# Seeding the gate banks of an LSTM recurrence for two steps at a time

## The chip, the cores and the metric

One core of a Trainium2 chip runs the whole program. The metric is device time in microseconds (us) of one launch. The engines named below are PE (TensorE matmul), PEld (its weight loads), DVE (VectorE), ACT (ScalarE), POOL (GpSimd) and SP (the queue that issues the stores).

## The reference, cut to what matters

An attention block is followed by an LSTM over 512 positions for a batch of 8 sequences, hidden width 256, and by a routed feed-forward over 8 experts. Nothing but the recurrence and what runs beside it is touched.

```
xW = einsum('ntd,dg->ntg', x, Wx) + b
def step(carry, xw_t):
    prev_h, prev_c = carry
    a = xw_t + prev_h @ Wh                  # 4 gates of 256
    i, f, o = sigmoid(a[:, :256]), sigmoid(a[:, 256:512]), sigmoid(a[:, 512:768])
    g = tanh(a[:, 768:])
    next_c = f * prev_c + i * g
    next_h = o * tanh(next_c)
    return (next_h, next_c), next_h
```

## The kernel before, in words

Gates stand on partitions, in the order f, g, i, o of two groups of 128 each (groups 0 and 1 are f, 2 and 3 are g, 4 and 5 are i, 6 and 7 are o); the batch of 8 is the moving dimension. Each gate has a PSUM bank: `f_ps`, `g_ps`, `i_ps`, `o_ps`. All products are of f16 halves: a weight is `whh` + `whl`, a hidden state is a high and a low f16 part in the ring `hs`. The part of the gates that comes from x, the share, is made 16 steps (one sub-block, `SB`) ahead and kept as two f16 halves in `now[:, par, step, group, 2 * B]`.

One step T (i is T modulo 16) goes through the engines in this order:

- PE, `step`: puts the shares into the banks by products with a 128x128 identity. `put_share_halves` (L1379 to L1383) makes one matmul for `i_ps`, with the high and the low half side by side; `put_share` (L1372 to L1377) makes two matmuls, high then low, for each of `g_ps`, `f_ps` and `o_ps`. The first matmul of a bank has start=True. The puts wait for the readers of the bank in step T-1: `update_ready` (all of the last step's addends and the candidate), `tanh_done`, `cell_kept`, `o_done`.
- PE then waits for `hi_ready` and runs 32 matmuls before the g gate is full: f low weights (4), i low weights (4), g low weights (4), a wait for `lo_ready`, i high weights on both halves of h (`high_halves`, 4, then `i_full`), f high weights (8, then `f_full`), g high weights (8, then `g_full`). Behind them come the two o puts and 12 o products (`o_full`), and then `side`.
- `side` (L1446) is PE's other work of the step: the router's six small products at i = 0, the two f32 transposes of x1 into `rx_ps` (`turn_x1`) at i = `TURN_AT` = 14, up to two matmuls of 512 columns of the previous sub-block's experts (`expert_pair`, seven of them over four steps, so one where i % 4 is 3 and two else), and the share products of the next sub-block, so many as the list `SHARES` says.
- ACT: sigmoid of f (L1537), of i (L1540, from the sum that DVE made), tanh of g (L1543), sigmoid of o (L1546), tanh of the new cell (L1549), a copy of the cell (L1550), then its own side work: taking shares out (L1515), and after the transposes the copy of x1 into `acc` (L1524), which tells `acc_init`.
- DVE: adds the two halves of i (L1699), multiplies f by the old cell (L1704), waits for all three addends and makes the new cell with a scan (L1707), then the high half of h (L1711, `hi_ready`), h (L1713) and the low half (L1715, `lo_ready`), then the experts' sums (L1690).
- POOL splits shares and x into halves and gathers x1 for the transposes (`xt`); SP stores `acc`.

Each engine runs its queue in the order written; only semaphores tie them. The loop is written out in full, 32 sub-blocks of 16 steps.

Of the kernel before, what the change touches and what calls it, by code (L numbers as in the profile page):

```python
# [9 lines left out]
ALU = mybir.AluOpType  # L10
ACT = mybir.ActivationFunctionType
AX = mybir.AxisListType

P = 128
B, L, D = 8, 512, 256
# [1182 lines left out]
SB = 16  # L1198
SUBS = L // SB
TURN = 2 * SB  # L1200
RING = TURN
UP = 16.0
# [1 line left out]
CHUNK = 512  # L1204
STORES = 24
GATE_STEPS = 11
TURN_AT = 14
SHARES = [0, 3, 3, 6, 3, 3, 3, 6, 3, 3, 3, 6, 3, 3, 0, 0]
OWN, SPAN, APART = 3 * B, 9 * B, 4 * B
HALF = D // 2  # L1210

# [25 lines left out]
def recurrence(nc, ahead, x1, out):  # L1238
# [16 lines left out]
    with ExitStack() as ctx:  # L1255
# [40 lines left out]
        factors = g_ps[:, 448:448 + 2 * PAIR].rearrange("p (n x) -> p n x", n=2)  # L1296
        cells = f_ps[:, 384:384 + 2 * PAIR].rearrange("p (n x) -> p n x", n=2)

        def gate_columns(bank, n):

            own = bank[:, OWN:OWN + SPAN * n].rearrange("p (g x) -> p g x", g=n)[:, :, 0:2 * APART]
            return own.rearrange("p g (s x) -> p g s x", s=2)[:, :, :, 0:B]

        def other(a, n):
# [6 lines left out]
        def halves(a):  # L1311
            return a.rearrange("p (k n) -> p k n", k=KD)

        def cand_of(p):

            return factors[:, p, :].rearrange("p (k n s) -> p k n s", k=KD, s=2)[:, :, :, 1]

        def turns(eng, body):

            for u in range(SUBS // 2):  # L1320
                body(u, first=(u == 0), last=(u == SUBS // 2 - 1))

        def share_step(n):

# [22 lines left out]

        @block.tensor
        def _(pe):
            def products(bank, w, part, slot, g0, g1, stop):  # L1350

                first = max(slot - 3, 0)
                for g in range(g0, g1):
                    at = OWN + SPAN * (g - g0) - B * (slot - first)
                    for k in range(KD):
                        mm = pe.matmul(bank[:, at:at + 4 * B], w[:, k, g * P:(g + 1) * P],  # L1356
                                       hs[:, k, part, first * B:(first + 4) * B], start=False, stop=stop,
                                       skip_group_check=True)
                return mm

            def high_halves(bank, slot, g0, g1):

                first = slot - slot % 2
                for g in range(g0, g1):
                    at = OWN + SPAN * (g - g0) - B * (slot - first)
                    out = bank[:, at:at + 2 * APART].rearrange("p (s n) -> p s n", s=2)[:, :, 0:2 * B]
                    for k in range(KD):
                        mm = pe.matmul(out, whh[:, k, g * P:(g + 1) * P], hs[:, k, :, first * B:(first + 2) * B],  # L1368
                                       start=False, stop=True, skip_group_check=True)
                return mm  # L1370

            def put_share(par, i, bank, a, z):  # L1372

                for part in range(2):
                    pe.matmul(gate_columns(bank, z - a)[:, :, 0, :], ident16[:, :],  # L1375
                              now[:, par, i, a:z, part * B:(part + 1) * B], start=(part == 0), stop=False,
                              skip_group_check=True)  # L1377

            def put_share_halves(par, i, bank, a, z):  # L1379

                pe.matmul(gate_columns(bank, z - a), ident16[:, :],  # L1381
                          now[:, par, i, a:z, :].rearrange("p g (s b) -> p g s b", s=2), start=True, stop=False,
                          skip_group_check=True)  # L1383

            def share_term(sub, n):

# [59 lines left out]
            def side(sub, par, i, routing, sharing):  # L1446
                m = sub - 1
                if routing and i == 0:
                    if isinstance(sub, int) and sub == 1:
                        pe.wait_ge(experts_in, 48)  # L1450
                    route(m, par)
                if i == TURN_AT and sub < SUBS:
                    turn_x1(sub)
                if routing:
                    expert_pair(m, par, i // 4, 2 * (i % 4), min(2 * (i % 4) + 2, 7))
                if sharing:
                    for n in range(6 * GC):
                        if share_step(n) == i:
                            share_term(sub + 1, n)

            def step(sub, par, i, routing, sharing):
                T, slot = SB * sub + i, (SB * par + i - 1) % RING
                if i == 0:
                    pe.wait_ge(now_done, GC * sub + GC)
                pe.wait_ge(update_ready, 3 * T + 3)
                put_share_halves(par, i, i_ps, 4, 6)
                if T == 0:
                    pe.wait_ge(clear, 2)
                else:
                    pe.wait_ge(tanh_done, T)  # L1470
                put_share(par, i, g_ps, 2, 4)
                if T:
                    pe.wait_ge(cell_kept, T)
                put_share(par, i, f_ps, 0, 2)
                pe.wait_ge(hi_ready, T + 1)
                products(f_ps, whl, 0, slot, 0, 2, False)
                products(i_ps, whl, 0, slot, 4, 6, False)
                products(g_ps, whl, 0, slot, 2, 4, False)
                pe.wait_ge(lo_ready, T + 1)
                high_halves(i_ps, slot, 4, 6).then_inc(i_full, 1)  # L1480
                products(f_ps, whh, 0, slot, 0, 2, False)
                products(f_ps, whh, 1, slot, 0, 2, True).then_inc(f_full, 1)
                products(g_ps, whh, 0, slot, 2, 4, False)
                products(g_ps, whh, 1, slot, 2, 4, True).then_inc(g_full, 1)
                pe.wait_ge(o_done, T + 1)
                put_share(par, i, o_ps, 6, 8)
                products(o_ps, whl, 0, slot, 6, 8, False)
                products(o_ps, whh, 0, slot, 6, 8, False)
                products(o_ps, whh, 1, slot, 6, 8, True).then_inc(o_full, 1)
                side(sub, par, i, routing, sharing)  # L1490

            def body(u, first=False, last=False):
# [12 lines left out]
        def _(act):  # L1505
# [12 lines left out]
            def side(u, par, i, routing, sharing):  # L1518
                sub = 2 * u + par
                m = sub - 1  # L1520
                if i == TURN_AT and sub < SUBS:
                    act.wait_ge(xt_full, sub + 1)
                    act.wait_ge(out_sent[1 - par], 16 * u + 16)
                    act.copy(acc[:, 1 - par, :], rx_ps[:, 0:D]).then_inc(acc_init, 1)  # L1524
                if routing and i == 1:
                    act.wait_ge(gate_step, GATE_STEPS * m + 3)
                    act.activation(sig_p[:, :], zexp[:, :], ACT.Sigmoid).then_inc(sig_done, 1)
                    act.activation(sig_n[:, :], zexp[:, :], ACT.Sigmoid, scale=-1.0).then_inc(sig_done, 1)
                if sharing:
                    for c in range(GC):  # L1530
                        if share_step(6 * c + 5) == i:
                            take_share(sub + 1, c)

            def step(u, par, i, routing, sharing):
                T, p = SB * (2 * u + par) + i, i % 2
                act.wait_ge(f_full, T + 1)
                act.activation(halves(f[:, p, :]), gate_columns(f_ps, 2)[:, :, 0, :], ACT.Sigmoid, scale=1.0 / UP  # L1537
                               ).then_inc(f_done, 1)
                act.wait_ge(i_added, T + 1)
                act.activation(other(addends[:, p, :], 0), pre_i, ACT.Sigmoid, scale=1.0 / UP  # L1540
                               ).then_inc(update_ready, 1)
                act.wait_ge(g_full, T + 1)
                act.activation(cand_of(p), gate_columns(g_ps, 2)[:, :, 0, :], ACT.Tanh,  # L1543
                               scale=0.5 / UP).then_inc(update_ready, 1)
                act.wait_ge(o_full, T + 1)
                act.activation(halves(o[:, p, :]), gate_columns(o_ps, 2)[:, :, 0, :], ACT.Sigmoid, scale=1.0 / UP  # L1546
                               ).then_inc(o_done, 1)
                act.wait_ge(cell_done, T + 1)
                act.activation(tc[:, p, :], cell_of(p), ACT.Tanh).then_inc(tanh_done, 1)  # L1549
                act.copy(old[:, p, :], cell_of(p)).then_inc(cell_kept, 1)  # L1550
                side(u, par, i, routing, sharing)
# [80 lines left out]
        def _(dve):  # L1632
# [63 lines left out]
            def step(sub, par, i, routing, adding):  # L1696
                T, p, slot = SB * sub + i, i % 2, SB * par + i
                dve.wait_ge(i_full, T + 1)
                dve.tensor_reduce(halves(pre_i), gate_columns(i_ps, 2).rearrange("p g s b -> p g b s"), AX.X, ALU.add  # L1699
                                  ).then_inc(i_added, 1)  # L1700
                if T == 0:
                    dve.wait_ge(clear, 2)
# [165 lines left out]
```

## Time and profile before

| | |
|---|---|
| median of 3 runs | 2637.37 us (2631.76, 2637.37, 2637.8) |
| the profiled execution | 2637.94 us |
| its span | 2636.1 us, so 1.84 us lie around the span |
| granted TensorE clock, mean | 0.998 of full |
| busy share of the span | PE 98%, PEld 85%, DVE 69%, ACT 53%, POOL 25% |
| the recurrence | first L1711 at 1646.5 us, last at 2623.6 us |

Busy PE time counts overlapped matmuls from start to end, so 98% does not say that PE had no room.

### The profile page before, as it was taken

How to read it: one execution, taken by the hardware profiler on the slowest of the kernel's cores; microseconds unless marked ns; L12 is line 12 of the kernel's file. 1: busy time of each engine (PE TensorE's matmuls, PEld its weight loads, DVE VectorE, ACT ScalarE, POOL GpSimd, SP SyncE). 2: the span in 40 equal slices, each digit the busy share in tenths (PEclk: the TensorE clock that was granted, in tenths of full speed). 3: DMA queues.
4: the chain of work that ended last, by engine and by line, in shares of the span. 5: the costliest groups of instructions: out<-in, count | busy, mean ns of one | idle time of the engine just before them, and what ended most of it. 6: DMA issues, size and time to landing. Idle time of an engine off the chain costs nothing. (4 is left out here: it accounts for less than half of the span.)

```text
span 2636.1 us, 95876 instructions
## 1 busy us (share of the span) xinstructions
PE 2588.9 (98%) x37206; PEld 2245.8 (85%) x37206; DVE 1826.7 (69%) x6081; ACT 1409.9 (53%) x5238; POOL 652.9 (25%) x1009
## 2 busy tenths in 40 slices
PE   7999999999999999999999998999999999999999
PEld 6888888878888888788888887888888888888887
DVE  6676677757666666666666666677777777777776
ACT  4555555555555555555555555455555555555453
POOL 0142234512222222122222222222222222222220
PEclk9999999999999999999999999999999999999999
DMA  5443344246554555455545554000000000000000
GB/s 178 145 135 128 128 147 151 100 163 200 179 175 158 196 178 179 133 192 181 179 149 195 178 179 154 4 10 9 8 8 8 8 9 10 8 8 8 8 8 12
DMA packets 129628, 277.30 MB, mean 105 GB/s; under 512 B 17958, under 2 KB 45862, under 8 KB 123144
## 3 DMA queue, kind: packets, MB, share of 16 engines
q1 hardware_dynamic: 124584, 253.27, 29.5%
q0 software_dynamic: 3584, 14.70, 1.4%
q8 instruction: 255, 4.18, 0.7%
q10 hardware_dynamic: 1088, 4.19, 0.4%
q14 instruction: 117, 0.96, 0.1%
HBM read 173.55 MB, written 98.57 MB: 103 GB/s over the span
## 5 line engine op out<-in xcount | busy, mean ns | idle before, releaser
L1067 POOL TENSOR_TENSOR prob<-prob,rinv 128x512 f32<-128x512 f32 x256 | 259.6, 1040 | 817.8 <-DVE rinv L1113 816.0
L1537 ACT ACTIVATE f_ps<-f_ps 128x16 f32<-128x16 f32 x512 | 86.0, 168 | 350.0 <-PE f_ps L1356 350.0
L1003 ACT ACTIVATE prob<-prob,nmax 128x512 f32<-128x512 f32 x256 | 184.5, 721 | 162.3 <-DVE nmax L1105 162.3
L1120 DVE COPY dist<-dist_ps 128x320 f32<-128x320 f32 x256 | 124.9, 488 | 121.4 <-PE dist_ps L819 120.9
L1583 POOL TENSOR_TENSOR now<-share,now 128x128 f16<-128x128 f32 x248 | 106.0, 427 | 343.7 <-DVE hs L1715 203.2
L1356 PE MATMUL f_ps<-hs,whh 128*128 128x32 f16 x4096 | 180.0, 176 | 0.0
L1356 PE MATMUL g_ps<-hs,whh 128*128 128x32 f16 x4096 | 179.7, 176 | 0.0
L1356 PE MATMUL o_ps<-hs,whh 128*128 128x32 f16 x4096 | 179.7, 176 | 0.0
L1690 DVE SCALAR_TENSOR_TENSOR acc<-ffn_ps,pick,acc 128x128 f32<-128x128 f32 x512 | 173.7, 341 | 1.8 <-PE ffn_ps L1442 1.6
L1105 DVE CUSTOM_DVE_ANT_0 prob<-bank,prob 128x512 f32<-128x512 f32 x256 | 169.8, 685 | 2.5 <-DMA prob<-skew 1.6
L1442 PE MATMUL ffn_ps<-weh,hs 128*128 128x512 f16 x512 | 171.0, 377 | 0.0
L1011 ACT COPY dist<-dist_ps 128x320 f32<-128x320 f32 x256 | 108.6, 424 | 112.1 <-PE dist_ps L819 109.8
L819 PE MATMUL bank<-part,wh 128*128 128x512 f32 x512 | 165.0, 403 | 0.4 <-DVE rel_l L1087 0.4
L497 DVE TENSOR_TENSOR h_lo<-gelu,h_hi 128x512 fp32r<-128x512 f32 x192 | 139.5, 765 | 37.1 <-ACT h_hi L365 36.6
L819 PE MATMUL dist_ps<-rel_h,qp_h 128*128 128x320 f32 x512 | 160.1, 313 | 3.4 <-DVE dist L1120 1.6
L1704 DVE TENSOR_TENSOR addends<-f_ps,old_cell 128x16 f32<-128x16 f32 x512 | 89.7, 175 | 103.1 <-ACT f_ps L1537 103.0
L1087 DVE TENSOR_TENSOR pt_l<-bank,pt_h 128x512 fp32r<-128x512 f32 x256 | 158.4, 680 | 0.5 <-ACT pt_h L988 0.5
L819 PE MATMUL dist_ps<-rel_h,qp_l 128*128 128x320 f32 x512 | 158.1, 309 | 0.0
L819 PE MATMUL dist_ps<-rel_l,qp_h 128*128 128x320 f32 x512 | 158.1, 309 | 0.0
L1711 DVE TENSOR_TENSOR hs<-out_gate,o_ps 128x16 f16<-128x16 f32 x512 | 87.5, 171 | 100.7 <-ACT o_ps L1549 96.5
L362 ACT ACTIVATE gelu<-h_ps,bias 128x512 f32<-128x512 f32 x192 | 132.2, 689 | 37.6 <-DVE h_lo L497 18.8
L336 PE MATMUL y_ps<-h_hi,w2h 128*128 128x512 f32 x384 | 150.4, 392 | 0.0
(248 smaller groups left out, 8597.1 us busy)
## 6 DMA issues: line engine op xcount, KB each, us to landing
skew<-dist SPq DMA_DIRECT2D x256, 320.0 KB, 2.8
prob<-skew SPq DMA_DIRECT2D x256, 256.0 KB, 3.0
raw<-in_w_dram SPq DMA_DIRECT2D x46, 1024.0 KB, 5.1
part<-context SPq DMA_DIRECT2D x34, 1024.0 KB, 5.3
context<-split POOLq DMA_DIRECT2D x8, 1024.0 KB, 5.0
raw_w<-in_wqkvo_dram SPq DMA_DIRECT2D x5, 1024.0 KB, 7.6
x_raw<-in_xT_dram SPq DMA_DIRECT2D x9, 512.0 KB, 5.4
x<-in_xT_dram ACTq DMA_DIRECT2D x4, 1024.0 KB, 11.1
```

Source lines behind the costliest of these rows:

```text
L336: mm = pe.matmul(y_ps[oc][:, :], w2[:, c, oc * P:(oc + 1) * P], h[:, c, :], start=(c == 0 and n == 0), stop=(c == KH - 1 and n == 2))
L362: act.activation(g[:, oc % GELUS, :], h_ps[oc % GELUS][:, :], ACT.Gelu_apprx_tanh, bias=bias[:, at, oc:oc + 1]).then_inc(gelu_done, 1)
L497: dve.tensor_tensor(h_lo[:, oc, :], g[:, oc % GELUS, :], h_hi[:, oc, :].bitcast(F32), ALU.subtract).then_inc(lo_done, 1)
L819: mm = pe.matmul(out, a, x, start=start and i == 0, stop=stop and i == len(terms) - 1)
L1003: act.activation(prob[:, i, :], prob[:, i, :], ACT.Exp, scale=-1.0, bias=nmax[:, i:i + 1], accum_out=total[:, i:i + 1]).then_inc(exp_done, 1)
L1067: pool.tensor_tensor(prob[:, i, :], prob[:, i, :], rinv[:, i:i + 1].to_broadcast([P, L]), ALU.mult).then_inc(prob_done, 1)
L1087: dve.tensor_tensor(lo, view(banks[BANK[name]][:, :]), hi.bitcast(F32), ALU.subtract).then_inc(freed, 1)
L1105: dve.tensor_tensor_reduce(out=prob[:, i, :], in0=banks[BANK[f"s{slot}.{q}"]][:, :], in1=prob[:, i, :], scale=-1.0, scalar=3.0e38, op0=ALU ...
L1120: dve.tensor_copy(dist[:, q, HALF_WIN:WIN], dist_ps[1][:, 0:HALF_WIN]).then_inc(dist_right, 1)
L1356: mm = pe.matmul(bank[:, at:at + 4 * B], w[:, k, g * P:(g + 1) * P], hs[:, k, part, first * B:(first + 4) * B], start=False, stop=stop, sk ...
L1442: mm = pe.matmul(bank[:, :], hidden(par, part, k), w[:, k, cols], start=False, stop=(n == 6))
L1690: dve.scalar_tensor_tensor(out=acc[:, buf, cols], in0=ffn_ps[n // 4 % 2][:, (e % 2) * D + HALF * half: (e % 2) * D + HALF * (half + 1)], s ...
```

## The change

The bank of each gate gets a second region, `NEXT` = 22 * B = 176 columns behind the first. Odd steps use it and even steps the first. The shares of steps i and i + 1 are put at once, in even steps only: `put_shares` makes two matmuls of 32 columns (2 steps, 2 groups, 8 each) for g, for f and for o, where `put_share` made two of 16 columns in every step; `put_share_halves` makes two matmuls in even steps, one for each step. Odd steps make no puts, and wait neither for `update_ready`, `tanh_done` nor `o_done` on PE; `cell_kept` is waited for in every step. So a pair of steps has 8 puts where it had 14.

Two of the four g products with low weights (group 3) go behind `f_full`, and the two f products of group 0 with high weights and the high half of h go ahead of the wait for `lo_ready`. Twelve matmuls still stand ahead of `lo_ready`, 16 ahead of `i_full` and 32 ahead of `g_full`; ahead of `f_full` stand 22 where 24 stood.

The transposes of x1 move from the side work of step 14 to that of step 15, but for the last sub-block, where they stay at 14.

```diff
-TURN_AT = 14
+NEXT = 22 * B
...
-        def gate_columns(bank, n):
+        def gate_columns(bank, n, p):
-            own = bank[:, OWN:OWN + SPAN * n].rearrange("p (g x) -> p g x", g=n)[:, :, 0:2 * APART]
+            at = OWN + NEXT * p
+            own = bank[:, at:at + SPAN * n].rearrange("p (g x) -> p g x", g=n)[:, :, 0:2 * APART]
...
+        def turn_step(sub):
+            return SB - 1 if sub < SUBS - 1 else SB - 2
...
-            def products(bank, w, part, slot, g0, g1, stop):
+            def products(bank, p, w, part, slot, g0, g1, stop, skip=0):
...
-                    at = OWN + SPAN * (g - g0) - B * (slot - first)
+                    at = OWN + NEXT * p + SPAN * (g - g0 + skip) - B * (slot - first)
...
-            def put_share(par, i, bank, a, z):
+            def put_shares(par, i, bank, a, z):
+                both = bank[:, OWN:OWN + 2 * NEXT].rearrange("p (t x) -> p t x", t=2)[:, :, 0:SPAN * (z - a)]
+                out = both.rearrange("p t (g x) -> p t g x", g=z - a)[:, :, :, 0:B]
                 for part in range(2):
-                    pe.matmul(gate_columns(bank, z - a)[:, :, 0, :], ident16[:, :],
-                              now[:, par, i, a:z, part * B:(part + 1) * B], start=(part == 0), stop=False,
-                              skip_group_check=True)
+                    pe.matmul(out, ident16[:, :], now[:, par, i:i + 2, a:z, part * B:(part + 1) * B],
+                              start=(part == 0), stop=False, skip_group_check=True)
             def put_share_halves(par, i, bank, a, z):
-                pe.matmul(gate_columns(bank, z - a), ident16[:, :],
-                          now[:, par, i, a:z, :].rearrange("p g (s b) -> p g s b", s=2), start=True, stop=False,
-                          skip_group_check=True)
+                for p in range(2):
+                    pe.matmul(gate_columns(bank, z - a, p), ident16[:, :],
+                              now[:, par, i + p, a:z, :].rearrange("p g (s b) -> p g s b", s=2), start=(p == 0),
+                              stop=False, skip_group_check=True)
...
-                if i == TURN_AT and sub < SUBS:
+                if sub < SUBS and i == turn_step(sub):
                     turn_x1(sub)
...
-                pe.wait_ge(update_ready, 3 * T + 3)
-                put_share_halves(par, i, i_ps, 4, 6)
-                if T == 0:
-                    pe.wait_ge(clear, 2)
-                else:
-                    pe.wait_ge(tanh_done, T)
-                put_share(par, i, g_ps, 2, 4)
+                if i % 2 == 0:
+                    pe.wait_ge(update_ready, 3 * T + 3)
+                    put_share_halves(par, i, i_ps, 4, 6)
+                    if T == 0:
+                        pe.wait_ge(clear, 2)
+                    else:
+                        pe.wait_ge(tanh_done, T)
+                    put_shares(par, i, g_ps, 2, 4)
                 if T:
                     pe.wait_ge(cell_kept, T)
-                put_share(par, i, f_ps, 0, 2)
+                if i % 2 == 0:
+                    put_shares(par, i, f_ps, 0, 2)
                 pe.wait_ge(hi_ready, T + 1)
-                products(f_ps, whl, 0, slot, 0, 2, False)
-                products(i_ps, whl, 0, slot, 4, 6, False)
-                products(g_ps, whl, 0, slot, 2, 4, False)
+                products(f_ps, i % 2, whl, 0, slot, 0, 2, False)
+                products(i_ps, i % 2, whl, 0, slot, 4, 6, False)
+                products(g_ps, i % 2, whl, 0, slot, 2, 3, False)
+                products(f_ps, i % 2, whh, 0, slot, 0, 1, False)
                 pe.wait_ge(lo_ready, T + 1)
-                high_halves(i_ps, slot, 4, 6).then_inc(i_full, 1)
-                products(f_ps, whh, 0, slot, 0, 2, False)
-                products(f_ps, whh, 1, slot, 0, 2, True).then_inc(f_full, 1)
-                products(g_ps, whh, 0, slot, 2, 4, False)
-                products(g_ps, whh, 1, slot, 2, 4, True).then_inc(g_full, 1)
-                pe.wait_ge(o_done, T + 1)
-                put_share(par, i, o_ps, 6, 8)
+                high_halves(i_ps, i % 2, slot, 4, 6).then_inc(i_full, 1)
+                products(f_ps, i % 2, whh, 0, slot, 1, 2, False, 1)
+                products(f_ps, i % 2, whh, 1, slot, 0, 2, True).then_inc(f_full, 1)
+                products(g_ps, i % 2, whl, 0, slot, 3, 4, False, 1)
+                products(g_ps, i % 2, whh, 0, slot, 2, 4, False)
+                products(g_ps, i % 2, whh, 1, slot, 2, 4, True).then_inc(g_full, 1)
+                if i % 2 == 0:
+                    pe.wait_ge(o_done, T + 1)
+                    put_shares(par, i, o_ps, 6, 8)
...
```

The readers on ACT and DVE only get the region's number p = i % 2 passed to `gate_columns`, and ACT's copy L1524 moves with the transposes.

## Rows read from the trace of the kernel before

**Rows 1.** The page: the granted TensorE clock in 40 slices, tenths of full.
```profile
PEclk9999999999999999999999999999999999999999
```

**Rows 2.** Waits, 1700 to 2600 us: who waited for whom, us in total, times, longest.
```profile
DVE addends L1704 <- ACT f_ps L1537: 94.7, 470, 0.2
```

**Rows 3.** Timeline of step 9: start us, us, instruction, xcount [idle before].
```profile
2305.08 0.35 PE L1356 MATMUL g_ps<-hs,whh 128*128 128x32 f16 x8
2305.26 0.17 ACT L1537 ACTIVATE f_ps<-f_ps 128x16 f32<-128x16 f32 x1 [0.38 <-PE f_ps L1356]
2305.28 0.19 PE L1375 MATMUL o_ps<-now,ident 128*128 128x16 f16 x2
...
2305.46 0.17 ACT L1543 ACTIVATE g_ps<-g_ps 128x16 f32<-128x16 f32 x1
2305.47 0.17 DVE L1704 TENSOR_TENSOR addends<-f_ps,old_cell 128x16 f32<-128x16 f32 x1 [0.20 <-ACT f_ps L1537]
2305.63 0.59 PE L1442 MATMUL ffn_ps<-weh,hs 128*128 128x512 f16 x2
2305.68 0.23 DVE L1707 TENSOR_TENSOR_SCAN f_ps<-g_ps,addends 128x32 f32<-128x32 f32 x1
2305.81 0.18 ACT L1546 ACTIVATE out_gate<-o_ps 128x16 f32<-128x16 f32 x1 [0.18 <-PE o_ps L1356]
2305.94 0.17 ACT L1549 ACTIVATE o_ps<-f_ps 128x16 f32<-128x16 f32 x1
...
2306.06 0.27 PE L1402 MATMUL rx_ps<-xs_h,wxh 128*128 128x128 f16 x2
2306.14 0.17 DVE L1711 TENSOR_TENSOR hs<-out_gate,o_ps 128x16 f16<-128x16 f32 x1 [0.23 <-ACT o_ps L1549]
...
2306.22 0.18 PE L1381 MATMUL i_ps<-now,ident 128*128 128x32 f16 x1
...
2306.25 0.20 PE L1375 MATMUL g_ps<-now,ident 128*128 128x16 f16 x2
...
2306.37 0.27 PE L1356 MATMUL f_ps<-hs,whl 128*128 128x32 f16 x4
```

**Rows 4.** Groups by line on DVE, 1645 to 2636 us: busy us, mean ns | idle before.
```profile
L1707 DVE TENSOR_TENSOR_SCAN f_ps<-g_ps,addends 128x32 f32<-128x32 f32 x512 | 118.4, 231 | 17.7
...
L1704 DVE TENSOR_TENSOR addends<-f_ps,old_cell 128x16 f32<-128x16 f32 x512 | 89.7, 175 | 103.1 <-ACT f_ps L1537 103.0
```

**Rows 5.** Timeline of the one step whose sum for i came late.
```profile
2007.07 0.18 ACT L1540 ACTIVATE addends<-i_ps 128x16 f32<-128x16 f32 x1
...
2007.14 0.18 ACT L1543 ACTIVATE g_ps<-g_ps 128x16 f32<-128x16 f32 x1
...
2007.36 0.23 DVE L1707 TENSOR_TENSOR_SCAN f_ps<-g_ps,addends 128x32 f32<-128x32 f32 x1
```

**Rows 6.** Timeline of DVE: h written at the end of three steps.
```profile
2287.05 0.17 DVE L1711 TENSOR_TENSOR hs<-out_gate,o_ps 128x16 f16<-128x16 f32 x1 [0.23 <-ACT o_ps L1549]
...
2315.68 0.17 DVE L1711 TENSOR_TENSOR hs<-out_gate,o_ps 128x16 f16<-128x16 f32 x1 [0.23 <-ACT o_ps L1549]
...
2317.65 0.17 DVE L1711 TENSOR_TENSOR hs<-out_gate,o_ps 128x16 f16<-128x16 f32 x1 [0.23 <-ACT o_ps L1549]
```

**Rows 7.** Timeline of PE: the side work of steps 14 and 15.
```profile
2315.17 0.42 PE L1429 MATMUL rx_ps<-ident,xt 128*128 128x128 f32 x2
2315.42 0.38 PE L1442 MATMUL ffn_ps<-weh,hs 128*128 128x512 f16 x1
...
2315.98 0.25 PE L1356 MATMUL f_ps<-hs,whl 128*128 128x32 f16 x4
...
2317.13 0.38 PE L1442 MATMUL ffn_ps<-wel,hs 128*128 128x512 f16 x1
2317.35 0.18 PE L1381 MATMUL i_ps<-now,ident 128*128 128x32 f16 x1
2317.67 0.21 PE L1375 MATMUL g_ps<-now,ident 128*128 128x16 f16 x2
```

More of the change, by code:

```diff
@@ L1359, in products, with high_halves @@
                 return mm
-            def high_halves(bank, slot, g0, g1):
+            def high_halves(bank, p, slot, g0, g1):
                 first = slot - slot % 2
                 for g in range(g0, g1):
-                    at = OWN + SPAN * (g - g0) - B * (slot - first)
+                    at = OWN + NEXT * p + SPAN * (g - g0) - B * (slot - first)
                     out = bank[:, at:at + 2 * APART].rearrange("p (s n) -> p s n", s=2)[:, :, 0:2 * B]
@@ L1485, in step @@
-                pe.wait_ge(o_done, T + 1)
-                put_share(par, i, o_ps, 6, 8)
-                products(o_ps, whl, 0, slot, 6, 8, False)
-                products(o_ps, whh, 0, slot, 6, 8, False)
-                products(o_ps, whh, 1, slot, 6, 8, True).then_inc(o_full, 1)
+                high_halves(i_ps, i % 2, slot, 4, 6).then_inc(i_full, 1)
+                products(f_ps, i % 2, whh, 0, slot, 1, 2, False, 1)
+                products(f_ps, i % 2, whh, 1, slot, 0, 2, True).then_inc(f_full, 1)
@@ new lines, in step @@
+                products(g_ps, i % 2, whl, 0, slot, 3, 4, False, 1)
[4 more added lines that the diff above has]
+                    put_shares(par, i, o_ps, 6, 8)
+                products(o_ps, i % 2, whl, 0, slot, 6, 8, False)
+                products(o_ps, i % 2, whh, 0, slot, 6, 8, False)
+                products(o_ps, i % 2, whh, 1, slot, 6, 8, True).then_inc(o_full, 1)
@@ L1520, in side @@
                 m = sub - 1
-                if i == TURN_AT and sub < SUBS:
+                if sub < SUBS and i == turn_step(sub):
                     act.wait_ge(xt_full, sub + 1)
@@ L1536, in step @@
                 act.wait_ge(f_full, T + 1)
-                act.activation(halves(f[:, p, :]), gate_columns(f_ps, 2)[:, :, 0, :], ACT.Sigmoid, scale=1.0 / UP
+                act.activation(halves(f[:, p, :]), gate_columns(f_ps, 2, p)[:, :, 0, :], ACT.Sigmoid, scale=1.0 / UP
                                ).then_inc(f_done, 1)
@@ L1542, in step @@
                 act.wait_ge(g_full, T + 1)
-                act.activation(cand_of(p), gate_columns(g_ps, 2)[:, :, 0, :], ACT.Tanh,
+                act.activation(cand_of(p), gate_columns(g_ps, 2, p)[:, :, 0, :], ACT.Tanh,
                                scale=0.5 / UP).then_inc(update_ready, 1)
                 act.wait_ge(o_full, T + 1)
-                act.activation(halves(o[:, p, :]), gate_columns(o_ps, 2)[:, :, 0, :], ACT.Sigmoid, scale=1.0 / UP
+                act.activation(halves(o[:, p, :]), gate_columns(o_ps, 2, p)[:, :, 0, :], ACT.Sigmoid, scale=1.0 / UP
                                ).then_inc(o_done, 1)
@@ L1698, in step @@
                 dve.wait_ge(i_full, T + 1)
-                dve.tensor_reduce(halves(pre_i), gate_columns(i_ps, 2).rearrange("p g s b -> p g b s"), AX.X, ALU.add
+                dve.tensor_reduce(halves(pre_i), gate_columns(i_ps, 2, p).rearrange("p g s b -> p g b s"), AX.X, ALU.add
                                   ).then_inc(i_added, 1)
```

## The prediction

> **What bounds the kernel now.** I read the page first. The granted clock is full in all 40 slices [rows 1], so nothing below is a matter of the clock. The change touches only the recurrence, so I went to the waits of that stretch: DVE's multiplication of f by the old cell waits for ACT's sigmoid of f in every step [rows 2]. Waits between ACT, DVE and PE like this one, a fifth of a us each, say that a chain of small operations sets the pace, not the amount of PE's work. The timeline of one step shows the chain [rows 3]. The links of step 9: 32 matmuls, eight of which take 0.20 us (2305.08 to 2305.28), so 0.025 each; ACT's sigmoid of f and tanh of g, which start 0.20 apart, as their banks are full eight matmuls apart; the scan at 2305.68; the tanh of the cell at 2305.94; the write of h at 2306.14; PE's first product of step 10 at 2306.37, 0.06 after that write has ended. A step is as long as one write of h lies behind the other.
>
> How even this is the writes of h tell [rows 6]. From 2287.05 to 2315.68 lie 15 steps, 28.63 us, or 1.909 each. The sixteenth, to 2317.65, takes 1.97: 0.06 more. So there are two kinds of step, and the change has a part for each.
>
> **Which of two legs releases the scan.** The scan waits for f times the old cell and for g. Both legs end within a hundredth of a us of each other, so I work the gap out from means. Counted from the start of ACT's sigmoid of f: the f leg is this sigmoid, the hand to DVE, 175 ns of L1704 and the hand from DVE to itself, which is the scan's idle time, 17.7 us over 512 = 34.6 ns [rows 4]. The g leg is 200 ns, an ACT operation of the same length (0.17 in both rows) and the same hand from ACT to DVE [rows 3]. The equal parts cancel: 175 + 34.6 - 200 = 9.6 ns by which the f leg is the later. One step shows the scan released by g: there the candidate starts at 2007.14, takes 0.18, and the scan starts at 2007.36, 0.03 to 0.04 after its end [rows 5]. So the hand from ACT to DVE is about 34 ns too, and no slower release is hidden behind the f leg.
>
> **The change part by part.**
>
> The order of products. 22 matmuls stand ahead of `f_full` where 24 stood, and 32 ahead of `g_full` as before. The f leg starts 2 x 25 = 50 ns earlier and ends 40 ns ahead of the g leg, which stays where it is. The scan starts 9.6 ns earlier, and what comes behind it follows at once if the tanh of the cell can. It starts 0.13 after the sigmoid of o [rows 3]; ACT starts its next operation 0.07 to 0.08 after one of the same kind (sigmoid of i, then tanh of g [rows 5]), so 0.12 is enough. The wait for `lo_ready` stays behind 12 matmuls. The sum for i has its bank full behind 16 as before. Result: 511 steps by 9.6 ns = -4.9 us. The bounds of this term are 0, if something that I do not see holds the scan, and 40 + 10 = 50 ns a step if g too were earlier, which the count of 32 excludes.
>
> The puts. In an ordinary step they lie under the wait for h: the i put starts at 2306.22, the g puts 0.03 later and the four puts of g and f 0.025 apart, so the queue is free at 2306.35, and the first product starts at 2306.37 [rows 3]. Taking them away from odd steps gives nothing while h is the later. What it gives is room, and an even step needs some: six puts where five stood. Price of a put of 32 columns in four runs of 8: the i put already has this form, 0.03 to its successor [rows 3], against 0.025 for the 16 columns of the others. I take 30 ns, the nearest row; the bounds are 25 and 53, the spacing of 128 columns (three from 2306.06 to 2306.22 [rows 3]). The place with the least room is the one shown: two expert matmuls and three share products stand ahead of step 10. Room now: 0.02, and some 14 ns more because the first of four products behind a wait takes 0.27 for the four and in a stream 0.25 [rows 3, 7], which a late queue would save: 0.03. Then: the o puts of the odd step before are gone, +50; six puts of 30 for 130 before, -50; the shorter step, -10. The room is 20 ns then, and the limit for a put is (180 + 20) / 6 = 33 ns. An odd step gains 130 of room, less 10 for the wider o puts ahead of it. Result: 0. The waits that are left out in odd steps had ended long before; the even steps wait for what they waited for, with nothing new queued behind. Even steps put their o shares before the o products, and `o_full` is 10 ns later there, under the 0.05 that separate ACT's earliest start from the tanh.
>
> The transposes. They take 0.25 (2315.17 to 2315.42), with two expert matmuls behind them of 0.21 each, and the f product starts at 2315.98, 0.13 after h has been written and not 0.06 [rows 6, 7]: PE is late, and the step is 0.06 longer. Side work of step 15 is one expert matmul (2317.13, the next put at 2317.35), and then PE idles till h at 2317.65 plus 0.17 [rows 6, 7]. From 2317.13: 0.25 + 0.22 + 0.18 for six puts, -0.05 for the o puts, ends at 2317.73, and the product is not due before 2317.65 + 0.17 + 0.06 - 0.01 = 2317.87. So 0.14 of room, and the lateness is gone. Finer, 1.966 - 1.909 = 57 ns by 31 sub-blocks (the first has no expert matmuls beside them) = -1.8 us. What moves along: ACT's copy into `acc` now stands at the start of step 0, which has no share to take out; in a step that has one ACT still idles 0.38 ahead of its sigmoid of f [rows 3], and the copy, of twice the columns, has that for cover; the router's products at step 0 wait for it but come 1.2 us into the step; POOL's gather for the next transposes is at step 5; no DMA is issued elsewhere. If that cover failed, step 0 would be late by what was won.
>
> **Sum.** -4.9 - 1.8 = -6.7 us. The profiled execution has 2637.94, of which the span is 2636.1: 2631.3 for it. The median of the three runs is 0.57 lower: 2630.7 us, -0.25%.
>
> **The rivals.**
>
> (a) Wide puts are dear. A put into four runs in two regions costs near the upper bound. At 53 ns: 6 x 53 - 200 = 118 ns late into each of steps 2, 6, 10 and 14, and 68 into 4, 8 and 12 (the side work ahead of them is one 512-column matmul of 215 less and three share products of 160 more, say 50 less), so 676 ns by 31 = 21 us, less 6.7: 2652. It turns into a loss from about 42 ns a put. The Trainium skill (PSUM — Partial Sum Buffer, Specifications (TRN2)) speaks for this one: "any non-contiguous AP slows matmuls significantly". By that rule the sum would be this rival's. The i put's 30 ns speak against it: it has four runs as well [rows 3]. What no row has is the stride of 176 columns between regions. 7% for a loss over 0.3%, 4% for a part of it that leaves no change.
>
> (b) The scan doesn't move, because another event stands just behind the f leg. Only the transposes count: 2635.6. Against it speaks the step of rows 5, for it the fact that a hundredth of a us is the size of the matter. 13%.
>
> (c) The transposes stay late, now into step 0: -4.9 alone, 2632.5. The room of 0.14 speaks against. 4%.
>
> (d) Odd steps start sooner. PE's first product behind a wait costs 14 ns more than in a stream; with no puts ahead of it the queue is empty, and if this surcharge fell away in 256 steps, 3.6 us more would be won: 2627.1. Against: after a long idle time the surcharge is there too, as two g puts take 0.21 at 2317.67 and two o puts in a stream 0.19 [rows 3, 7]. 8%.
>
> **How the numbers follow.** A change of 0.3% (8 us) is about what a measurement of this kernel can tell from none; the three runs of before lie 6 us apart. The forecast case has 64% and its own range is 2627.5 to 2633.5, the run's scatter included; a third of it lies beyond 0.3%. Faster by over 0.3%: 0.64 x 0.35 + 0.08 = 0.30. Slower: 0.07. Within: 0.63. The range of 8 in 10 goes from 2625.5, below (d), to 2637, above (b).
>
> **What would show it.** The step from write of h to write of h falls from 1.909 to about 1.899, even and odd alike; the scan starts 0.03 after the tanh of g has ended, and 0.07 after L1704; no step of 1.97 is left, at 14 or at 0; PE idles longer before odd steps. Wrong would be: even steps longer than odd ones (a), the scan's idle time still at 34.6 ns (b), a late step 0 (c), odd steps shorter (d), or a granted clock below full in the recurrence.

## The result, and the profile after

| | before | after |
|---|---|---|
| median, us | 2637.59 (6 runs, 2631.76 to 2645.03) | 2650.77 (6 runs, 2646.83 to 2656.37) |
| time after / time before | | 1.0050, 95% interval 1.0035 to 1.0064 |
| profiled execution, us | 2637.94, span 2636.1 | 2653.82, span 2652.0 |

The kernel is 13 us slower; the forecast was 2630.7, 7 us faster. The interval lies above 1.003, so "slower by over 0.3%", which had 7%, is what happened.

The page after shows that the clock is no part of it. The granted clock is at 9 tenths or more in all 40 slices, as in [rows 1], and its mean is 0.997 of full where it was 0.998.

```profile
span 2652.0 us, 93060 instructions
...
PEclk9999999999999999999999999999999999999999
```

I read the length of the recurrence from the line that writes h, first and last start of 512. Before, they lie at 1646.5 and 2623.6, 977.1 apart; the row after has 988.7. So 11.5 us of the difference lies in the recurrence (977.11 and 988.65 by the starts to a hundredth). The other 4 us of the two profiled spans lie ahead of it (the first write at 1646.5 and at 1650.8), where the change touches nothing. In the other traces below, with the same work ahead of it, the first write comes anywhere from 1646.4 to 1656.0. So the length of the recurrence tells more of the change than the total does.

```profile
L1723 DVE TENSOR_TENSOR hs<-out_gate,o_ps x512: 170/170/172, 1650.8 to 2639.5; 128x16 f16<-128x16 f32 x171
```

Next the single steps, as in [rows 6]: the timeline of DVE after, writes of h at the end of steps 0 to 3 of one sub-block.

```profile
2300.95 0.17 DVE L1723 TENSOR_TENSOR hs<-out_gate,o_ps 128x16 f16<-128x16 f32 x1
...
2302.92 0.17 DVE L1723 TENSOR_TENSOR hs<-out_gate,o_ps 128x16 f16<-128x16 f32 x1
...
2304.82 0.17 DVE L1723 TENSOR_TENSOR hs<-out_gate,o_ps 128x16 f16<-128x16 f32 x1
...
2306.79 0.17 DVE L1723 TENSOR_TENSOR hs<-out_gate,o_ps 128x16 f16<-128x16 f32 x1 [0.18 <-ACT o_ps L1561]
```

Step 2 takes 1.90: that is the forecast. Steps 1 and 3 take 1.97. Over the whole recurrence the even steps have 1.897 to 1.898 and the odd ones 1.970 to 1.972 on average, against 1.909 before. In this and in every later trace up to 14 single steps are longer than the rest for other causes, which stay open (here two, of 2.04 and 1.93); the step lengths given below are those of the rest. The sum: 256 odd steps by +62 ns are +15.9, 255 even steps by -11.5 are -2.9, and the transposes give -1.8; together +11.2 of the 11.5.

What is longer in an odd step? The timeline after, between the write of h and the first products, of step 1 and then of step 2:

```profile
2300.83 0.18 ACT L1562 COPY old_cell<-f_ps 128x16 f32<-128x16 f32 x1
...
2301.23 0.18 PEld L1361 LDWEIGHTS f_ps<-hs,whl 128*128 128x128 f16 x4 [0.54 <-ACT old_cell L1562]
2301.26 0.25 PE L1361 MATMUL f_ps<-hs,whl 128*128 128x32 f16 x4
...
2302.79 0.27 PE L1409 MATMUL share_ps<-xs_h,wxh 128*128 128x128 f16 x2
2302.90 0.22 PE L1409 MATMUL share_ps<-xs_h,wxl 128*128 128x128 f16 x1
...
2302.96 0.20 PE L1388 MATMUL i_ps<-now,ident 128*128 128x32 f16 x2
...
2303.01 0.20 PE L1382 MATMUL g_ps<-now,ident 128*128 128x32 f16 x2
...
2303.06 0.20 PE L1382 MATMUL f_ps<-now,ident 128*128 128x32 f16 x2
...
2303.14 0.27 PE L1361 MATMUL f_ps<-hs,whl 128*128 128x32 f16 x4
```

In step 2, with six puts ahead of it, the first f product starts 0.05 after the end of the write of h (2302.92 + 0.17), where it was 0.06 before. In step 1, with no puts ahead of it and no weights loaded for half a us (PEld idle for 0.54), it starts 0.14 after that end (2300.95 + 0.17). The label of this idle time deserves distrust: it names ACT's copy of the cell, which ended at 2301.01, 0.22 before the weights were loaded. The waits after, 1700 to 2600 us, put the same label on 233 such steps.

```profile
ACT f_ps L1549 <- PE f_ps L1361: 309.9, 466, 1.0
...
PEld f_ps L1361 <- ACT old_cell L1562: 71.9, 233, 0.7
```

```profile
L1484 PEldq EVENT_SEMAPHORE  x256: 51/51/51, 1651.0 to 2637.7; - x128
...
L1484 PEldq EVENT_SEMAPHORE  x1: 51/51/51, 2301.2 to 2301.2; - x1
```

These are 256 instructions of 51 ns, one for each odd step, and the kernel before has none at its line of this wait (L1475) or of the other (L1473). The two waits, for `cell_kept` and for `hi_ready`, used to have a put between them, so each had a matmul to stand on. In odd steps the put is gone and both fall on the first f product. One of them, the second written, is carried by a semaphore instruction of its own, and that one begins only once h has been written (2301.12); the weights are loaded behind it (2301.23). That is how the traces read; the experiments test it.

### The profile page after: what moved, and what is told of

It is laid out like the page before. It is cut to its first block and busy times, and to the rows that moved or that the text cites. A ratio compares the mean times of both kernels' runs of the same rounds, so it can differ in the third digit from the quotient of the medians.

```text
span 2652.0 us, 93060 instructions
## 1 busy us (share of the span) xinstructions
PE 2582.6 (97%) x35670; PEld 2202.0 (83%) x35670; DVE 1824.7 (69%) x6081; ACT 1443.0 (54%) x5238; POOL 652.8 (25%) x1009
## 5 line engine op out<-in xcount | busy, mean ns | idle before, releaser
L1361 PE MATMUL f_ps<-hs,whh 128*128 128x32 f16 x4096 | 231.5, 176 | 0.0
L1361 PE MATMUL g_ps<-hs,whl 128*128 128x32 f16 x2048 | 205.9, 176 | 0.0
L1361 PEld LDWEIGHTS f_ps<-hs,whh 128*128 128x128 f16 x4096 | 175.0, 96 | 0.0
L1361 PEld LDWEIGHTS f_ps<-hs,whl 128*128 128x128 f16 x2048 | 88.0, 96 | 84.6 <-ACT old_cell L1562 84.5
L1361 PE MATMUL f_ps<-hs,whl 128*128 128x32 f16 x2048 | 132.2, 178 | 25.9 <-DVE hs L1723 12.4
```

## The experiments

Four theories of the odd steps. **A:** the wait written second gets an instruction of its own, which costs some 75 ns if that wait is the late one, and nothing if it is the one satisfied long before. **A2:** any two waits on one matmul cost this, in either order. **B:** an odd step is late because PE's queue was empty and idle before it. **C:** the second region of the banks makes products or readers slower. Intervals are for time over the time of the kernel before, 95%.

**The two waits swapped, in odd steps of the changed kernel (e1_swapped).**

```diff
-                if T:
-                    pe.wait_ge(cell_kept, T)
                 if i % 2 == 0:
+                    if T:
+                        pe.wait_ge(cell_kept, T)
                     put_shares(par, i, f_ps, 0, 2)
                 pe.wait_ge(hi_ready, T + 1)
+                if i % 2:
+                    pe.wait_ge(cell_kept, T)
```

> The changed kernel with one pair of lines exchanged: in odd steps PE waits for hi_ready first and for cell_kept second, instead of the other way round. Theory A (two waits in a row on one matmul: the second is carried out by a separate semaphore instruction, and only behind it may the weight load start; 75 ns in each of 256 odd steps): now the separate instruction waits for something long done and h is waited for by the weight load itself, so odd steps fall from 1.972 to about 1.897 us and the time by 256 x 75 ns = 19 us, to about 2631.5. Theory A2 (any pair of waits costs, whatever the order): odd steps stay at 1.972, time at 2650. Theory B (a product starts late because no put stands ahead of it and PE's queue is empty) and theory C (the second region of the banks is slow): 1.972 and 2650 too.

Measured: 2629.64 us (10 runs) against 2640.08 (25 runs), ratio 0.9974 (0.9956 to 0.9992). Its semaphore instructions by line:

```profile
L1486 PEldq EVENT_SEMAPHORE  x256: 51/51/51, 1648.3 to 2616.9; - x128
...
L1486 PEldq EVENT_SEMAPHORE  x1: 51/51/51, 2301.8 to 2301.8; - x1
```

The timeline around the second of these, between two writes of h:

```profile
2301.72 0.17 DVE L1725 TENSOR_TENSOR hs<-out_gate,o_ps 128x16 f16<-128x16 f32 x1 [0.23 <-ACT o_ps L1563]
...
2301.94 0.16 PEld L1361 LDWEIGHTS f_ps<-hs,whl 128*128 128x128 f16 x4
2301.94 0.27 PE L1361 MATMUL f_ps<-hs,whl 128*128 128x32 f16 x4
...
2303.61 0.17 DVE L1725 TENSOR_TENSOR hs<-out_gate,o_ps 128x16 f16<-128x16 f32 x1 [0.23 <-ACT o_ps L1563]
```

And the writes of h, by line over the run:

```profile
L1725 DVE TENSOR_TENSOR hs<-out_gate,o_ps x512: 170/171/172, 1648.2 to 2618.7; 128x16 f16<-128x16 f32 x171
```

The same 256 instructions are there, now with the line of `cell_kept`. In this step it starts at 2301.8, before h is complete (2301.89), and the first product starts 0.05 after h is. The step is 1.89 long and the recurrence 970.5. Two lines in another order are worth 18 us of it; 256 steps by 75 ns would be 19. No puts stand ahead of the odd steps here either, and the second region is used as before. A2, B and C all want the odd steps to stay slow: all three fall.

**The two waits apart: the low products of i go ahead of those of f (e2_apart).**

```diff
                 pe.wait_ge(hi_ready, T + 1)
-                products(f_ps, i % 2, whl, 0, slot, 0, 2, False)
                 products(i_ps, i % 2, whl, 0, slot, 4, 6, False)
+                if i % 2:
+                    pe.wait_ge(cell_kept, T)
+                products(f_ps, i % 2, whl, 0, slot, 0, 2, False)
```

> The changed kernel with the two waits on different matmuls: the four i products with low weights go ahead of the four f products, hi_ready stands before the i products, and in odd steps cell_kept before the f products. No put stands ahead of odd steps and the second region is used, as in the changed kernel. Theories A and A2 (two waits on one matmul): odd steps at 1.897, time about 2631.5. Theory B (empty queue) and theory C (second region): 1.972 and 2650.

Measured: 2631.31 us (10 runs), against the same 25 runs a ratio of 0.9968 (0.9950 to 0.9987), recurrence 970.1, steps 1.896 to 1.899 but for five of 1.96 to 2.08. The trace has no semaphore instruction at the line of either wait. With a matmul for each wait the cost is gone too, and the swap is not better than that. The writes of h:

```profile
L1725 DVE TENSOR_TENSOR hs<-out_gate,o_ps x512: 170/171/172, 1647.2 to 2617.3; 128x16 f16<-128x16 f32 x171
```

**The suspected cost alone, in the kernel before (e3_before_two, e4_before_two_rev).** Here nothing of the change is present: one queue of puts in every step, one region. A second wait for `cell_kept`, long satisfied, is added ahead of the wait for `hi_ready`, and in the other kernel behind it.

```diff
                 put_share(par, i, f_ps, 0, 2)
+                if T:
+                    pe.wait_ge(cell_kept, T)
                 pe.wait_ge(hi_ready, T + 1)
```

> The kernel before with one wait more in each step: cell_kept, already waited for by the f puts, is waited for once more just ahead of the wait for hi_ready. Nothing else. Theory A and A2: each of 511 steps is longer by 75 ns, 1.909 becomes 1.984, the step of the transposes 1.97 (PE is late there anyway) may hide part of it, so 38 us more, about 2675. Theories B and C: 2637.6, as before, since the puts stand ahead of every step and there is one region.

```diff
                 pe.wait_ge(hi_ready, T + 1)
+                if T:
+                    pe.wait_ge(cell_kept, T)
                 products(f_ps, whl, 0, slot, 0, 2, False)
```

> The kernel before with the same wait more, but behind the wait for hi_ready. Theory A (the separate instruction carries the second wait, which is long done here): 1.909 a step and 2637.6, no change. Theory A2 (any pair costs): 1.984 and 2675.

Measured, against the same 25 runs: ahead of it 2676.75 us (4 runs), ratio 1.0152 (1.0120 to 1.0184); behind it 2642.95 (10 runs), ratio 1.0010 (0.9990 to 1.0031). The first kernel's semaphore instructions over the run and in one step, its writes of h, and the timeline of that step:

```profile
L1477 PEldq EVENT_SEMAPHORE  x511: 51/51/51, 1656.2 to 2669.3; - x171
...
L1477 PEldq EVENT_SEMAPHORE  x1: 51/51/51, 2302.0 to 2302.0; - x1
...
L1713 DVE TENSOR_TENSOR hs<-out_gate,o_ps x512: 170/171/173, 1656.0 to 2671.0; 128x16 f16<-128x16 f32 x171
```

```profile
2301.83 0.17 DVE L1713 TENSOR_TENSOR hs<-out_gate,o_ps 128x16 f16<-128x16 f32 x1 [0.23 <-ACT o_ps L1551]
...
2301.99 0.20 PE L1375 MATMUL f_ps<-now,ident 128*128 128x16 f16 x2
...
2302.15 0.25 PE L1356 MATMUL f_ps<-hs,whl 128*128 128x32 f16 x4
...
2303.82 0.17 DVE L1713 TENSOR_TENSOR hs<-out_gate,o_ps 128x16 f16<-128x16 f32 x1 [0.23 <-ACT o_ps L1551]
```

The same views of the second kernel:

```profile
L1477 PEldq EVENT_SEMAPHORE  x511: 51/51/51, 1655.4 to 2631.9; - x171
...
L1477 PEldq EVENT_SEMAPHORE  x1: 51/51/51, 2302.9 to 2302.9; - x1
...
L1713 DVE TENSOR_TENSOR hs<-out_gate,o_ps x512: 170/171/173, 1655.3 to 2633.7; 128x16 f16<-128x16 f32 x171
```

```profile
2302.81 0.17 DVE L1713 TENSOR_TENSOR hs<-out_gate,o_ps 128x16 f16<-128x16 f32 x1
...
2303.04 0.27 PE L1356 MATMUL f_ps<-hs,whl 128*128 128x32 f16 x4
...
2304.72 0.17 DVE L1713 TENSOR_TENSOR hs<-out_gate,o_ps 128x16 f16<-128x16 f32 x1 [0.18 <-ACT o_ps L1551]
```

Both have 511 such instructions of 51 ns. Ahead, the first product starts 0.15 after the end of h (2302.00) and the steps take 1.983 to 1.984. The recurrence is 1015.0 long, 37.9 us more than before or 1.4%, inside the interval of the ratio. Of these, 480 steps by 75 ns are 36.0. The 31 steps of the transposes, late already, lose only 0.02 each, 0.6 together. The rest is in eleven single steps of 2.01 to 2.37. That 511 x 75 ns come to 38 us as well is in part chance. Behind, the first product starts 0.06 after the end of h (2302.98), and the instruction, at 2302.9, starts ahead of it. The steps stay at 1.909. The recurrence is 978.5, 1.4 more than before, and that lies in 14 single steps of up to 2.14. In the first kernel the queue holds puts right up to the end of h (2301.99), so B is out once more. 75 ns in 256 steps are 19.2 us: what the odd steps lack after.

In all these kernels the late wait is the one for DVE and the early one that for ACT. No run pairs other waits, or three.

**The old puts with the rest of the change (e5_order_turn).** The kernel before, with the new order of products and the transposes at step 15. The cut shows the order; the move of the transposes is the one shown further down, at e8_before_turn.

```diff
...
-                products(g_ps, whl, 0, slot, 2, 4, False)
+                products(g_ps, whl, 0, slot, 2, 3, False)
+                products(f_ps, whh, 0, slot, 0, 1, False)
                 pe.wait_ge(lo_ready, T + 1)
                 high_halves(i_ps, slot, 4, 6).then_inc(i_full, 1)
-                products(f_ps, whh, 0, slot, 0, 2, False)
+                products(f_ps, whh, 0, slot, 1, 2, False, 1)
                 products(f_ps, whh, 1, slot, 0, 2, True).then_inc(f_full, 1)
+                products(g_ps, whl, 0, slot, 3, 4, False, 1)
...
```

> The kernel before with the new order of the products and the transposes at step 15, but with the old puts, five ahead of every step and two for o, and one region. If the puts for two steps at once are worth nothing (they lie under the wait for h), this has the steps of e1_swapped, 1.897 to 1.900 us, and its time: 0.25 to 0.3% under the kernel before, about 2631. If the puts did give something by themselves, the steps here are longer than those of e1_swapped.

Measured: 2631.88 us (12 runs) against 2639.54 (17 runs), ratio 0.9978 (0.9966 to 0.9989); recurrence 970.1, steps 1.896 to 1.900 but for four of 1.94 to 1.97.

```profile
L1712 DVE TENSOR_TENSOR hs<-out_gate,o_ps x512: 170/171/173, 1646.4 to 2616.5; 128x16 f16<-128x16 f32 x171
```

Against 970.5 with the new puts and the waits swapped, and a ratio of 0.9974 there: putting two steps at once is worth nothing that these runs can show.

**The other two parts, one at a time (e6, e7, e8).** With the waits swapped: once the transposes stay at step 14 (e6_swapped_turn14), once the old order of products (e7_swapped_old_order). Their cuts are against e1_swapped. And the kernel before with the transposes alone moved to step 15 (e8_before_turn), where ACT's copy moves by the same condition.

```diff
-            return SB - 1 if sub < SUBS - 1 else SB - 2
+            return SB - 2
```

> e1_swapped with the transposes back at step 14. My prediction gave the move 57 ns a sub-block. In e1_swapped step 15 has no puts, so PE has 130 ns more room ahead of it than in the kernel before, and needs 57: if the sum of PE's queue is right, the step into 15 stays at 1.897 to 1.90 here too, and the move is worth nothing beside the new puts. If lateness is not so additive, the step into 15 is longer than the others, up to 1.956.

```diff
-                products(g_ps, i % 2, whl, 0, slot, 2, 3, False)
-                products(f_ps, i % 2, whh, 0, slot, 0, 1, False)
+                products(g_ps, i % 2, whl, 0, slot, 2, 4, False)
...
-                products(f_ps, i % 2, whh, 0, slot, 1, 2, False, 1)
+                products(f_ps, i % 2, whh, 0, slot, 0, 2, False)
...
-                products(g_ps, i % 2, whl, 0, slot, 3, 4, False, 1)
```

> e1_swapped with the old order of the products (all four g products with low weights ahead of lo_ready, 24 matmuls ahead of f_full). The two legs of the scan: the f leg is 9.6 ns the later again, so every step goes back to about 1.908, 511 x 10 ns = 5 us slower than e1_swapped. If the gain of the even steps came from the puts, the steps stay at 1.898.

```diff
-                if i == TURN_AT and sub < SUBS:
+                if sub < SUBS and i == (SB - 1 if sub < SUBS - 1 else SB - 2):
                     turn_x1(sub)
...
```

> The kernel before with the transposes moved to step 15 alone. The step of 1.966 goes, none of another number comes: all steps at 1.908, sub-blocks shorter by 57 ns, 1.8 us in all. A rival: the lateness moves to the step into 0, which is then longer than 1.909.

Each of the three has one run, so they are read by the recurrence in the trace and not by the total (2637.45, 2644.57, 2637.28 us). Even there one trace says nothing of a us or less, as the 1.4 us above show, unless the single steps bear it out. The writes of h, in this order:

```profile
L1725 DVE TENSOR_TENSOR hs<-out_gate,o_ps x512: 170/172/173, 1653.1 to 2623.1; 128x16 f16<-128x16 f32 x171
```

```profile
L1723 DVE TENSOR_TENSOR hs<-out_gate,o_ps x512: 170/171/173, 1654.5 to 2630.2; 128x16 f16<-128x16 f32 x171
```

```profile
L1710 DVE TENSOR_TENSOR hs<-out_gate,o_ps x512: 170/171/173, 1647.6 to 2622.9; 128x16 f16<-128x16 f32 x171
```

970.0, 975.7 and 975.3. The order of products gives 975.7 - 970.5 = 5.2 us: with the old order the steps are back at 1.909, and so is the scan's idle time:

```profile
L1719 DVE TENSOR_TENSOR_SCAN f_ps<-g_ps,addends 128x32 f32<-128x32 f32 x512 | 118.4, 231 | 17.7
```

The transposes moved alone give 977.1 - 975.3 = 1.8 us. Of the 31 steps of 1.96 to 1.97 only the last is left, in the sub-block that keeps its transposes at 14, and no step 0 is long. With the new puts the move gives nothing (970.0 against 970.5, and no late step 15 in either): step 15 is odd and has no puts ahead of its products, so the transposes at 14 are no longer late there. The two parts remove the same lateness, and it can be counted once.

## Why the prediction was wrong, point by point

**The step that failed** is the last one of the puts: "Result: 0. The waits that are left out in odd steps had ended long before; the even steps wait for what they waited for, with nothing new queued behind." It looked at the waits that go and at the even steps. It did not look at the two waits that stay in the odd steps and now meet on one matmul. The right term is +75 ns x 256 = +19.2 us. With it the forecast for the recurrence is -6.7 + 19.2 = +12.5 us, and it measured +11.5. The total, 2630.7 + 19.2 = 2649.9, comes within 1 us of the measured 2650.77, but that is closer than the work deserves, as the part ahead of the recurrence differs by more from trace to trace. "Taking them away from odd steps gives nothing while h is the later" counted a put as work only; the f put had also been what the wait for `cell_kept` stood on. Nor did the list of signs foresee it: it has even steps longer than odd ones and odd ones shorter, but not odd ones longer.

The Trainium skill (Perfetto Trace Analysis, Identifying Dependency Chains) states that an instruction which waits on several engines may have semaphore instructions put ahead of it that carry the further waits. The trace agrees: two waits, on ACT and on DVE, and 256 instructions of 51 ns. Which of the two waits it carries, and when that costs time, the experiments show.

**Order of products: right.** Forecast -4.9 us, measured -5.2. The scan's idle time grew from 17.7 us [rows 4] to 38.1 over 512, which is 0.074 behind L1716 (0.07 was forecast), since it now waits for g. In one step after it starts 0.03 after the tanh of g has ended (2302.25 + 0.17, scan at 2302.45).

```profile
L1719 DVE TENSOR_TENSOR_SCAN f_ps<-g_ps,addends 128x32 f32<-128x32 f32 x512 | 118.5, 231 | 38.1
...
L1716 DVE TENSOR_TENSOR addends<-f_ps,old_cell 128x16 f32<-128x16 f32 x512 | 89.8, 175 | 77.5 <-ACT f_ps L1549 61.5
```

```profile
2302.20 0.17 DVE L1716 TENSOR_TENSOR addends<-f_ps,old_cell 128x16 f32<-128x16 f32 x1 [0.15 <-ACT f_ps L1549]
2302.25 0.17 ACT L1555 ACTIVATE g_ps<-g_ps 128x16 f32<-128x16 f32 x1
...
2302.45 0.23 DVE L1719 TENSOR_TENSOR_SCAN f_ps<-g_ps,addends 128x32 f32<-128x32 f32 x1
```

So a gap of a hundredth of a us can be worked out from the means of two rows and two idle times. Rival (b) is out.

**Price of a wide put: 25 ns, the lower bound.** 30 ns were assumed, with a limit of 33; in step 2 above two puts take 0.05 each time. Rival (a) gave 2652, and the time came out there by accident: it put the loss in even steps, and these are the short ones. The Trainium skill's rule that non-contiguous access slows matmuls significantly (PSUM — Partial Sum Buffer, Specifications (TRN2)) does not show in these puts: 32 columns in four runs take the same 25 ns as the 32 columns of a product, which lie in one run (eight in 0.20 [rows 3]). As 16 columns take 25 ns too [rows 3], something else sets this spacing, and it may cover a small slowdown.

**Transposes: right in size, one interaction missed.** -1.8 us alone, as worked out, and no late step 0, which excludes (c). The sum took 31 sub-blocks where the move reaches only 30, as the last keeps step 14; in the changed kernel the last one's lateness went as well, for want of puts in its step 15. That the puts' room in step 15 would have removed the same lateness was not seen; it changes nothing in the sum.

**Rival (d)** had an eye on the right place with the wrong sign: "with no puts ahead of it the queue is empty". The surcharge of the first product behind a wait is indeed gone in odd steps after (four products take 0.25 at 2301.26, and 0.27 at 2303.14, where the wait stands on the product itself), but only because the semaphore instruction has taken the wait, at several times the price. The gain that (d) put at 14 ns is inside the 75 ns: the first product starts 0.09 later (0.15 against 0.06 after the end of h, e3 and e4) and its stream is then about 14 ns shorter.

## What to carry to other kernels

Before work between two waits is deleted, ask what each wait will then stand on. If two fall on one instruction, write first the one that ends last, or reorder so that each has its own; here that turned a loss of 0.5% into a gain of 0.3%. Then ask whether the work was worth deleting: the order of products and the transposes alone, with the old puts, give the same gain (0.9978). In the trace the sign is a semaphore instruction at the line of the late wait, and an idle time put down to a releaser that had ended long before.

## What the runs showed of the hardware

Where two waits stood on one matmul, one behind ACT and one behind DVE, the second written was carried by an instruction of its own on PE's queue, 51 ns long. When that was the late wait, the step was about 75 ns longer (1.984 against 1.909, 511 of them); the 24 ns beyond the 51 stay open. When its semaphore had already been reached it cost nothing that shows (steps of 1.909 with 511 of them). A wait that stands on the product itself goes with some 0.02 once, in the first of four products (0.27 against 0.25). From the end of the write of h to the first product pass 0.05 to 0.06 with the wait on the product, and 0.14 to 0.15 with the wait in an instruction of its own.
